# Node products in groups of four tiles, and carried edge sums added by a product

### Which function is being tuned?

```python
def transformer_conv(x, ...):          # layer 0, twice
    q, k, v = x @ qw + qb, x @ kw + kb, x @ vw + vb
    ...                                # attention over the edges
    return out + x @ sw + sb

def layer1(x):  return concat([x, mean_of_neighbours], -1) @ W.T + b

def layer2(x):                         # three message layers
    h  = x @ W_enc + b_enc
    ea = edge_attr @ W_ee + b_ee
    for i in range(3):
        m    = relu(h[src] + ea) * edge_atten
        aggr = segment_sum(m, dst, num_segments=n)
        z = (1.0 + eps[i]) * h + aggr
        z = z @ W1[i] + b1[i]
        z = (z - bn_mean[i]) * rsqrt(bn_var[i] + 1e-5) * bn_gamma[i] + bn_beta[i]
        h = relu(relu(z) @ W2[i] + b2[i])
    return h

def layer3(x):  h = x @ W.T + b; ...   # attention over the edges, layernorm, elu
```

### What does the change do?

`node_linear` is unrolled over groups of four tiles. It transposes straight from the source, turns the next group before it multiplies the present one, and with 128 output columns writes four tiles into one PSUM bank, which one VectorE instruction evacuates. With 512 columns six banks are in use, one a tile. `gine_nodes` no longer touches `run_tab` for the carry: the gathers start at once, and the transposed z of each tile is the sum of three products in PSUM (h times a diagonal of 1 + eps, the carries times a 0/1 matrix `takes`, the gathered rows times the identity). The bias b2 is added by a product with one row of ones. VectorE makes `h_plus` and ScalarE makes `skip` from PSUM. `gine_prep` makes `takes` instead of `first_end`.

```diff
+        QUADS = [(t, min(t + 4, NT)) for t in range(0, NT, 4)]
-        def node_linear(sources, loads, cols, parts, tabs):
+        def node_linear(source, loads, cols, parts, tabs):
...
                     @block.scalar
                     def _(act):
-                        def step_of_windows(i):
-                            for s in range(S):
-                                later(act, tr_done, S * i)
-                                nc.scalar.copy(ins[s], sources[s][:, bass.ds(U * D * i, U * D)]).then_inc(staged, 1)
-                            for s in range(S):
-                                act.wait_ge(tr_done, S * i + s + 1)
-                                later(act, mm_done, U * i)
-                                nc.scalar.copy(outs[s][:, 0:512], bank[2 * s][:, 0:512]).then_inc(copied, 1)
-                                nc.scalar.copy(outs[s][:, 512:U * D], bank[2 * s + 1][:, 0:U * D - 512]).then_inc(copied, 1)
+                        for g, (lo, hi) in enumerate(QUADS):
+                            act.wait_ge(tr_done, g + 1)
+                            later(act, mm_done, 4 * (g - 1))
+                            nc.scalar.copy(turned[g % 2][:, 0:(hi - lo) * D], bank[g % 2][:, 0:(hi - lo) * D]).then_inc(copied, 1)
...
+                        turn(0)
                         pe.wait_ge(w_in, 16 * len(loads))
+                        for g, (lo, hi) in enumerate(QUADS):
+                            if g + 1 < len(QUADS):
+                                turn(g + 1)
+                            pe.wait_ge(copied, g + 1)
+                            if not wide:
+                                later(pe, evac, g - 5)
+                            for t in range(lo, hi):
+                                if wide:
+                                    later(pe, evac, evacs_of(t - 5))
+                                to = bank[2 + t % 6][:, 0:cols] if wide else bank[2 + g % 6][:, (t - lo) * D:(t - lo + 1) * D]
+                                nc.tensor.matmul(to, turned[g % 2][:, (t - lo) * P:(t - lo + 1) * P], wgt[:, 0:cols], start=True, stop=True).then_inc(mm_done, 1)
...
 gine_prep:
-                        nc.gpsimd.iota(row0, pattern=[[0, 1]], base=0, channel_multiplier=J, allow_small_or_imprecise_dtypes=True).then_inc(cleared, 1)
+                        nc.gpsimd.iota(takes, pattern=[[1, NT], [NT, P]], base=1, channel_multiplier=0, allow_small_or_imprecise_dtypes=True).then_inc(node_ids, 1)
...
+                        dve.wait_ge(node_ids, 1)
+                        link(nc.vector.tensor_scalar(takes, takes, colB[:, 3:4], None, ALU.is_equal))
...
 gine_nodes:
-                        nc.gpsimd.indirect_dma_start(out=first, out_offset=None, in_=run_tab,
-                                                     in_offset=bass.IndirectOffsetOnAxis(ap=first_end[:, 0:1], axis=0)).then_inc(r_in, 16)
-                        pool.wait_ge(carry_ready, 1)
-                        nc.gpsimd.indirect_dma_start(out=run_tab, out_offset=bass.IndirectOffsetOnAxis(ap=first_end[:, 0:1], axis=0),
-                                                     in_=carry, in_offset=None).then_inc(r_out, 16)
-                        pool.wait_ge(r_out, 16)
                         for t in range(NT):
                             nc.gpsimd.indirect_dma_start(out=agg_d[:, t, :], out_offset=None, in_=run_tab,
-                                                         in_offset=bass.IndirectOffsetOnAxis(ap=last_idx[:, t:t + 1], axis=0)).then_inc(g_in[t // U], 16)
+                                                         in_offset=bass.IndirectOffsetOnAxis(ap=last_idx[:, t:t + 1], axis=0)).then_inc(g_in[t // 4], 16)
...
+                                nc.vector.scalar_tensor_tensor(h_plus3[:, lo:hi, :], bank[4 + g % 2][:, 0:(hi - lo) * D].rearrange("p (t d) -> p t d", d=D), 0.0,
+                                                               b_edge.unsqueeze(1).to_broadcast([P, hi - lo, D]), ALU.max, ALU.add).then_inc(h_ready, 1)
...
+                            act.wait_ge(h_ready if layer < 2 else m2_done, g + 1)
+                            nc.scalar.activation(skip[:, lo * D:hi * D], bank[4 + g % 2][:, 0:n], ACT.Relu).then_inc(h_done, 1)
...
                     @block.tensor
                     def _(pe):
+                        for g, (lo, hi) in enumerate(QUADS):
+                            later(pe, copied, g - 1)
+                            pe.wait_ge(g_in[g], 16 * (hi - lo))
+                            for t in range(lo, hi):
+                                z = bank[g % 2][:, (t - lo) * P:(t - lo + 1) * P]
+                                nc.tensor.matmul(z, skip3[:, t, :], own, start=True, stop=False)
+                                nc.tensor.matmul(z, carry, takes[:, t * P:(t + 1) * P], start=False, stop=False)
+                                ins_ = nc.tensor.matmul(z, agg_d[:, t, :], ident[:, :], start=False, stop=True)
+                            ins_.then_inc(z_done, 1)
+                            pe.wait_ge(copied, g + 1)
+                            later(pe, y_done, g - 1)
+                            nc.tensor.matmul(bank[2 + g % 2][:, 0:(hi - lo) * D], w1, z_T[g % 2][:, 0:(hi - lo) * D], start=True, stop=True).then_inc(m1_done, 1)
+                            pe.wait_ge(y_done, g + 1)
+                            later(pe, h_done, g - 1)
+                            for t in range(lo, hi):
+                                h = bank[4 + g % 2][:, (t - lo) * D:(t - lo + 1) * D]
+                                nc.tensor.matmul(h, ones[0:1, :], bias[0:1, 0:D], start=True, stop=False)
+                                ins_ = nc.tensor.matmul(h, y_T[g % 2][:, (t - lo) * P:(t - lo + 1) * P], w2, start=False, stop=True)
+                            ins_.then_inc(m2_done, 1)
```

More of the change, by code:

```diff
@@ L179, in build @@
         stages = area(o, 4 * U * D)
-        stage_in, stage_in2, stage_T, stage_T2 = (stages[:, k * U * D:(k + 1) * U * D] for k in range(4))
         assert o + 4 * U * D <= BIGW
@@ L1029, in build @@
         SQRT = (ACT.Sqrt, col25[:, NT:2 * NT], col25[:, 3 * NT:4 * NT], {})
-        def node_linear(sources, loads, cols, parts, tabs):
+        QUADS = [(t, min(t + 4, NT)) for t in range(0, NT, 4)]
+        def node_linear(source, loads, cols, parts, tabs):
             with ExitStack() as ph:
[L1034 to L1037, removed]
+                w_in, tr_done, copied, mm_done, evac, tab_out = fresh(ph, "w_in", "tr_done", "copied", "mm_done", "evac", "tab_out")
+                turned = [stages[:, k * 512:(k + 1) * 512] for k in range(2)]
+                wide = cols > D
+                evacs_of = (lambda t: t * len(parts)) if wide else (lambda t: -(-t // 4))
                 with nc.Block() as block:
@@ L1043, in _ @@
                         sp.wait_ge(w_in, 16 * len(loads))
-                        for i in range(NT // U if tabs else 0):
-                            sp.wait_ge(evac, U * (i + 1) * len(parts))
-                            w = slice(U * i, U * (i + 1))
+                        for lo, hi in QUADS if tabs else ():
+                            sp.wait_ge(evac, evacs_of(hi))
                             for dst, src in tabs:
-                                sp.dma_start(dst[:, w, :], src[:, w, :]).then_inc(tab_out, 16)
+                                sp.dma_start(dst[:, lo:hi, :], src[:, lo:hi, :]).then_inc(tab_out, 16)
@@ L1084, in _, with turn @@
-                        step_of_windows(0)
-                        with nc.tensor.Fori(1, NT // U) as i:
-                            step_of_windows(i)
+                        def turn(g):
+                            lo, hi = QUADS[g]
+                            later(pe, copied, g - 1)
+                            for t in range(lo, hi):
+                                ins_ = nc.tensor.transpose(bank[g % 2][:, (t - lo) * P:(t - lo + 1) * P], source[:, t * D:(t + 1) * D], ident[:, :])
+                            ins_.then_inc(tr_done, 1)
@@ L1090, in _ @@
                         dve.wait_ge(w_in, 16 * len(loads))
[L1091 to L1095, removed]
+                        for g, (lo, hi) in enumerate(QUADS):
+                            if wide:
+                                for t in range(lo, hi):
+                                    dve.wait_ge(mm_done, t + 1)
+                                    for dst, stride, first_, last_ in parts:
+                                        nc.vector.tensor_tensor(dst[:, t * stride:t * stride + last_ - first_], bank[2 + t % 6][:, first_:last_], bias[:, first_:last_], ALU.add).then_inc(evac, 1)
+                            else:
+                                dve.wait_ge(mm_done, hi)
+                                nc.vector.tensor_tensor(parts[0][:, lo * D:hi * D].rearrange("p (t d) -> p t d", d=D), bank[2 + g % 6][:, 0:(hi - lo) * D].rearrange("p (t d) -> p t d", d=D),
```

(97 more changed lines are left out.)

71 lines of the change are left out of this document (10 added, 61 removed).

### What did one profiled run look like?

One profiled execution on the slowest core, in us unless ns is written; L12 is line 12 of the kernel. 1 busy time (PEld: TensorE's weight loads), 2 busy tenths in 40 slices (PEclk: granted clock), 3 DMA queues, 4 the chain that ended last, 5 costly groups with the idle time before them and its releaser, 6 DMA issues. The chain is left out here.

```text
span 6575.4 us, 52762 instructions
## 1 busy us (share of the span) xinstructions
PE 3334.6 (51%) x13796; PEld 2045.6 (31%) x13796; DVE 4172.9 (63%) x5389; ACT 1504.9 (23%) x3071; POOL 4137.0 (63%) x4239
## 2 busy tenths in 40 slices
PE   3477777756777766553343333434333343433363
PEld 2355555534555655231111111111111111111231
DVE  5577777766777777564555554555554555555597
ACT  0122222201222221002322322222232223222121
POOL 0477777726777775116777775777775777776221
PEclk7677777776777777775655566565556565655586
DMA  0476666627666664543333332333332333333241
GB/s 21 140 205 193 194 197 197 194 73 205 196 199 196 198 196 123 202 136 104 104 107 104 107 104 80 107 104 107 104 107 84 100 107 104 107 104 102 112 160 60
DMA packets 539815, 878.22 MB, mean 134 GB/s; under 512 B 85125, under 2 KB 382577, under 8 KB 531358
## 3 DMA queue, kind: packets, MB, share of 16 engines
q0 software_dynamic: 167968, 479.61, 25.0%
q1 hardware_dynamic: 371576, 395.35, 18.5%
HBM read 553.95 MB, written 320.67 MB: 133 GB/s over the span
## 5 line engine op out<-in xcount | busy, mean ns | idle before, releaser
L1241 POOL DMA_INDIRECT big<-h_tab,big x2352 | 2219.2, 944 | 806.1 <-issue 806.1
L1281 PE MATMUL psum<-big 128*128 128x512 f32 x1176 | 1088.0, 1080 | 1777.0 <-ACT big L1264 1776.6
L635 POOL DMA_INDIRECT big<-kv_tab,big x1664 | 1644.4, 988 | 535.3 <-issue 499.3
L1307 DVE TENSOR_TENSOR psum<-psum,big 128x1024 f32<-128x1024 f32 x294 | 555.7, 1890 | 1358.4 <-DMA big<-h_tab,big 1358.4
L1281 PEld LDWEIGHTS psum<-big 128*128 128x128 f32 x1176 | 342.7, 322 | 2358.5 <-ACT big L1264 2055.0
L1258 ACT COPY big<-big 128x1024 f32<-128x1024 f32 x294 | 563.4, 1916 | 2096.9 <-DVE big L1301 2096.9
L764 PE MATMUL psum<-big 128*128 128x136 f32 x3328 | 701.2, 362 | 501.1 <-DVE big L822 315.2
L764 PEld LDWEIGHTS psum<-big 128*128 128x128 f32 x3328 | 601.3, 254 | 597.1 <-issue 569.3
L674 ACT COPY big<-psum 125x128 f32<-125x128 f32 x1408 | 376.6, 267 | 1477.8 <-PE psum L720 1407.3
L1301 DVE TENSOR_TENSOR_SCAN big<-big,psum 128x1024 f32<-128x1024 bf16 x294 | 669.1, 2276 | 0.1
L712 PE MATMUL psum<-big 128*128 x4992 | 589.1, 267 | 107.4 <-DVE big L793 107.2
(11 more groups left out here) (389 smaller groups left out, 3299.5 us busy)
## 6 DMA issues: line engine op xcount, KB each, us to landing
run_tab<-big SPq DMA_DIRECT2D x294, 512.0 KB, 2.7
snap_tab<-big SPq DMA_DIRECT2D x176, 448.0 KB
item_tab<-big SPq DMA_DIRECT2D x208, 272.0 KB
big<-loc_tab SPq DMA_DIRECT2D x104, 512.0 KB, 4.6
big<-h_tab,big POOLq DMA_INDIRECT x2352, 2.5
big<-kv_tab,big POOLq DMA_INDIRECT x1664, 3.3
snap_tab<-big SPq DMA_DIRECT2D x176, 52.0 KB
kv_tab<-big SPq DMA_DIRECT2D x10, 640.0 KB, 2.9
```

The costliest lines, as they stand in the source:

```text
L635: nc.gpsimd.indirect_dma_start(out=kv[:, b % SLOTS, k, :], out_offset=None, in_=kv_tab, in_offset=bass.IndirectOffsetOnAxis(ap=src_item[:, ...
L1241: nc.gpsimd.indirect_dma_start(out=got[j % RING][:, k * D:(k + 1) * D], out_offset=None, in_=h_tab, in_offset=bass.IndirectOffsetOnAxis(ap ...
L1281: ins_ = nc.tensor.matmul(bank[2 * (j % DEEP) + k][:, :], ea_T[j % DEEP], w_blocks[:, k * 512:(k + 1) * 512], start=True, stop=True)
L1307: nc.vector.tensor_tensor(by_feature(msg[j % DEEP]), by_feature(msg[j % DEEP]), got[j % RING].rearrange("p (t f) -> p f t", f=D), ALU.add) ...
```

### How fast was the old version?

| what | value |
|---|---|
| median of 3 runs | 6580.4 us (6575.18 to 6582.34) |
| profiled execution, its own time | 6577.11 us |
| span of its trace | 6575.4 us |
| mean granted TensorE clock | 0.667 |
| busy TensorE, VectorE | 3334.6 us (51%), 4172.9 us (63%) |
| busy ScalarE, GpSimd | 1504.9 us (23%), 4137.0 us (63%) |
| last node stage, from its first work to the next stage's | 6073.77 to 6129.65 us |

### What was expected?

The prediction took TensorE's passes, in groups that do not overlap, to set the node stage's time: three stages 30 us longer, dense products 24 us less, about 6 us slower in sum, so 6587 us, range 6566 to 6612.

### Faster or slower?

The kernel needs nearly the same time, 0.38% more.

The kernel after takes 6606.97 us, the median of 9 runs (6592.16 to 6616.71), against 6580.44 us before (10 runs, 6574.11 to 6590.01). The ratio is 1.0038 with a 95% interval of 1.0028 to 1.0048: slower by 26.5 us. The profiled execution took 6612.7 us, its span 6611.0.

What follows compares the result with a forecast made beforehand.

Steps and rivals of the forecast that it cites:

- The dense products: In the five dense node products: about 6.5 us less for each wide one, 3.5 to 4 each narrow; 24 us in all.
- The earlier gathers: In the node stage: dropping the carried sums' fetch, add and write takes away 6.2 us before the gathers, and one gather of five.
- About 66 us: Each node stage: 7.6 + 6.25 x 8.5 + 3 for a slow first group + 2; 10 us longer, three times.
- A clock that stays low: Were TensorE's clock to stay at its lower level, the kernel would take beyond 6620 us.
- Serial groups: In the node stage nothing overlaps across groups, so copy and activation between products add near 1.7 us to each group's 8.5.
- The sum: Whole kernel: 30 us lost in node stages minus 24 gained in dense products, about 6 us slower, called no change.
- faster case: Node stage: z passes run close to 0.1 us with short gaps, only 4 us more each, 6566 us; chance of faster 0.2.

### Why was the prediction right in direction and short in size?

**The main cause.** The change made the kernel 26.5 us slower because the node stage adds the bias b2 by a product of one row of ones for each tile. With that product alone put on 128 rows (identity times b2 on every partition), as many products and the same waits, the kernel took 6545.0 us instead of 6607.0, and the three node stages 186.3 us instead of 247.1. The one-row product does two things. Alternating with 128-row products it stretches their spacing from 0.22 to 0.41 us at the 2.4 GHz level; and in or right behind it the granted clock falls, 0.71 to 0.79 after the first rise where 128 rows hold it at 0.96 to 1.00. The first is worth about 1.5 us a group (8 x 0.19), an estimate of 29 us for the 18.75 groups of three stages; the other 32 of the 60.8 us are then the clock's. Why one-row products lower the clock is not shown.

On the spacing, the Trainium skill's page TensorEngine Tiling (Array Packing), section Key Properties, says that changing the tiling mode drains TensorE. It gives no figure, and does not say that a plain product of one row is such a change. The traces fit it: 0.41 us for a product in alternation and 0.22 without, and with the one-row products in one piece, ahead of the four with W2, the last products of a group took 2.05 us, not 3.4. That a drain is what the time goes into, no run shows.

**The dense products, forecast 24 us less: right, and too small.** They gave 43.5 us in the traces, and with them alone changed the kernel took 6540.9 us, 43.0 less than before. The two wide ones (512 columns) gained 8.9 and 8.7 us where 6.5 were forecast, the three narrow ones (128 columns) 8.5 to 8.7 where 3.5 to 4 were. The forecast took away idle time of TensorE only. In the wide ones that term was right: busy time went from 28.94 to 26.80 us and the rest of the stage from 17.2 to 10.4, 6.8 less; what it left out is the 2.1 us of busy time. In the narrow ones both terms were too small: the idle time fell from 11.1 to 4.8 us, 6.2 less, and the busy time from 13.04 to 10.58. (The forecast read 19.0 us for a narrow one; from its loads to the next stage it took 24.1.) A step of five tiles before and a group of four after show it, the first from TensorE, the second from VectorE's evacuations:

```profile
2685.68 1.46 PE L1082 MATMUL psum<-wgt,big 128*128 128x128 f32 x10 [1.00 <-ACT big L1062]
...
2687.20 0.76 PE L1075 MATMUL psum<-ident,big 128*128 128x128 f32 x5
...
2688.96 1.46 PE L1082 MATMUL psum<-wgt,big 128*128 128x128 f32 x10 [1.00 <-ACT big L1062]
```

```profile
2660.22 0.69 DVE L1092 TENSOR_TENSOR skip<-psum,bias 128x512 f32<-128x512 f32 x1 [0.68 <-PE psum L1079]
...
2661.55 0.69 DVE L1092 TENSOR_TENSOR skip<-psum,bias 128x512 f32<-128x512 f32 x1 [0.64 <-PE psum L1079]
```

Five tiles took 3.28 us (2685.68 to 2688.96), with TensorE busy for 2.22 of them; four tiles take 1.33. That is 0.66 and 0.33 us a tile, some 8 us for 25 tiles, nearly the whole gain.

**The earlier gathers: right.** The first work on z was forecast 7.6 us into the node stage and started there, where it was 15.1 before.

**"About 66 us" for a node stage: the step that failed.** The prediction counted passes, and took the bias as more passes of the same kind, 2.3 us for the last products of a group, with the clock at its faster level after a slow first group. They took 3.4 us at that level and up to 5.4 where the clock fell early in them (first group of the first stage), and the clock did not stay: 82.4 us a stage on average, not 66. With the bias product on 128 rows the stage takes 62.1 us and a group 7.40 us, where 8.5 were forecast. So the count was a little high (a pass was taken as 0.146 us, the length of ten passes over ten; from start to start it is 0.11), and the assumption about the one-row product was off by 20 us a stage. A clock that stays low was named, with a time beyond 6620 us; the case between, a clock that falls once in every group, was not.

**Serial groups.** That nothing overlaps across groups was right: the waits for ScalarE stand in every group, 0.68 and 0.87 us. They are not the main reason why the clock falls. With both filled by products of 128 rows that nothing reads TensorE was busy 57.5 of 60 us, the clock was 0.80, and the kernel still took 6596.6 us. The Trainium skill's page TensorE: Matmul & The Clock Gate, section "A second HAM failure mode: psum-queue depth-cycling", puts a clock that goes up and down in another kernel down to short idle times of TensorE between groups of products. By that rule the kernel with the 128-row bias, with its waits of 0.68 and 0.87 us in every group, should show such a clock as well, and it was granted 0.96 to 1.00 there: such waits in every group do not make it go up and down here.

**The sum.** Forecast 30 - 24 = 6 us slower; measured 76.7 - 43.5 = 33.2 in the two traces and 26.5 in the medians. Both terms were too small, by 47 and by 20 us, and the errors partly cancelled. That 6607.0 us lies inside the forecast range of 6566 to 6612 is therefore luck: with the dense products at their true 43.5 us the forecast would have been near 6567, 40 us too low. (The forecast's faster case, 4 us more a node stage, adds up to 6568 us and not to the 6566 it gives.) Without the one-row product the new node stages cost little: 186.3 us against 170.4 in the trace of before, 16 for three, but only 9 against the 177.2 that the old node stages take in the kernel with only the dense products changed, whose time is 4.1 us below (6540.9 against 6545.0). The product that adds the carries is not to blame: taking it out and going through memory again made the kernel slower still, 6632.8 us. Its node stages took 19 us more, 17 of them because the work on z starts 5.8 us later in each. With the 128-row bias the same step left the node stages where they were (185.5 against 186.3 us).

### What carries over to other kernels?

A bias added by a product of one row was no cheap extra pass here: count it at the spacing that the trace shows for a change of form, and look at the granted clock behind it; the same sum with the identity as a 128-row operand took the last eight products of a group from 3.4 to 1.9 us here, and the clock stayed up. When a change makes TensorE the bound of a stage, forecast the stage twice, once at each clock level, and ask which of its products will hold the level. Two changes in one diff are worth undoing apart: here one won 43 us and the other lost 66 (6607.0 against 6540.9), 62 of them by one operand.

### What did the runs show of the hardware that was not expected?

A TensorE that is busy 57.5 of 60 us can still be granted 0.80 of its clock, when one-row products take their turn in it. Fewer products can save nothing: without the carries' product, but with the one-row bias, z has eight products instead of twelve a group, but the granted clock of the node stages was 0.57 to 0.62 where it had been 0.68 to 0.74, and from the first product of z on they took about as long in sum, 226 us against 224. Turning the one-row products into one piece for a group restored the spacing (7.56 us a group) but only part of the clock (0.77 to 0.83 over the stage, where 128 rows have 0.85 to 0.88), so the alternation and the one-row columns both seem to have a part in the clock. With the bias product on 128 rows it fell at most once a stage behind its first rise, and not again, with waits of 0.68 and 0.87 us in every group; what exactly lowers it stays open.
